# Whole head groups between scores, router scores in PSUM, the last states folded by GpSimd, and a router chain placed one step later

**Profile.** One profiled execution on the slowest core, in us unless ns is written; L12 is line 12 of the kernel. 1 busy time (PEld: TensorE's weight loads), 2 busy tenths in 40 slices (PEclk: granted clock), 3 DMA queues, 4 the chain that ended last, 5 costly groups with the idle time before them and its releaser, 6 DMA issues.

```text
span 241.4 us, 3529 instructions; the slowest of 8 cores (238.5 to 241.4 us)
## 1 busy us (share of the span) xinstructions
PE 192.8 (80%) x1266; PEld 130.3 (54%) x1266; DVE 178.7 (74%) x311; ACT 160.1 (66%) x249; POOL 130.0 (54%) x163
## 2 busy tenths in 40 slices
PE   6979687778754999979996556699867889889993
PEld 6847433345422459857864212543365648776871
DVE  4578899999999947894788873775563479686660
ACT  6279979995645325754653889998379984655451
POOL 4593999889975625997593306400001016553461
PEclk9997979999997699999999555999979999999998
DMA  5719993600000570007000000000000017002900
GB/s 117 197 14 190 291 310 88 271 0 0 3 0 3 108 240 0 3 3 230 35 0 3 0 1 0 1 3 0 0 0 3 1 33 233 0 3 41 241 6 22
DMA packets 7075, 16.24 MB, mean 67 GB/s; under 512 B 1185, under 2 KB 3090, under 8 KB 7058
## 3 DMA queue, kind: packets, MB, share of 16 engines
q1 hardware_dynamic: 7058, 16.02, 24.2%
HBM read 15.66 MB, written 0.36 MB: 66 GB/s over the span
## 4 chain that ended last, share of the span: by engine, by line
PE 35%; DVE 28%; ACT 13%; issue 9%; DMA 8%; POOL 4%; POOLq 1%; SPq 0%; DVEq 0%; ACTq 0%
PE pair L830 10%; DVE m_h L577 8%; PE pair L1207 5%; DMA m_b_sb<-b_rows 4%; PE bank L845 4%; PE bank L416 4%; ACT a_d L1189 3%; ACT a_d L1194 3%; DVE m_hc L584 3%; DMA e_c<-mix 3%; PE bank L1161 2%; PE bank L347 2%; DVE e_cu L931 2%; DVE a_d L1169 2%; ACT a_d L1185 2%
## 5 line engine op out<-in xcount | busy, mean ns | idle before, releaser
L905 POOL TENSOR_TENSOR e_h_lo<-e_h,e_h_hi 128x512 f16<-128x512 f32 (+1 forms) x36 | 40.0, 1114 | 44.9 <-ACT e_h_hi L885 44.9
L338 POOL TENSOR_TENSOR m_h<-m_b_sb,m_dx 128x512 f32<-128x512 f32 x30 | 39.7, 1350 | 7.2 <-DMA m_b_sb<-b_rows 3.8
L830 PE MATMUL pair<-e_x_hi,ew_gate_up_hi 128*128 128x256 f16 x136 | 37.2, 273 | 1.6 <-DVE e_h L917 0.8
L830 PE MATMUL pair<-e_x_hi,ew_gate_up_lo 128*128 128x256 f16 x136 | 37.1, 273 | 0.0
L830 PE MATMUL pair<-e_x_lo,ew_gate_up_hi 128*128 128x256 f16 x136 | 37.1, 273 | 0.0
L416 PE MATMUL bank<-m_hc,const_ident 128*128 128x512 f32 x64 | 33.3, 649 | 0.0
L577 DVE TENSOR_TENSOR_SCAN m_h<-pair,m_h 128x1024 f32<-128x1024 f32 x14 | 31.9, 2281 | 0.9 <-POOL m_h L338 0.9
L492 ACT ACTIVATE pair<-m_delta,mw_small 128x255 f32<-128x255 f32 x56 | 23.2, 461 | 7.9 <-DVE m_h L577 7.9
L879 ACT ACTIVATE pair<-pair 128x512 f32<-128x512 f32 x23 | 13.4, 581 | 16.9 <-PE pair L830 16.8
L885 ACT ACTIVATE e_h_hi<-e_h 128x512 f16<-128x512 f32 (+1 forms) x36 | 21.6, 600 | 3.2 <-DVE e_h L934 2.7
L1169 DVE TENSOR_SCALAR a_d<-bank 128x512 f32<-128x512 f32 x24 | 16.1, 687 | 10.0 <-PE bank L1161 8.2
(11 more groups left out here) (244 smaller groups left out, 425.8 us busy)
## 6 DMA issues: line engine op xcount, KB each, us to landing
e_c<-mix SPq DMA_DIRECT2D x13, 512.0 KB, 7.4
m_b_sb<-b_rows SPq DMA_DIRECT2D x7, 512.0 KB, 7.3
ew_raw_gate_up<-w_gate_up SPq DMA_DIRECT2D x4, 512.0 KB, 9.9
ew_raw_down<-w_down SPq DMA_DIRECT2D x2, 384.0 KB, 14.0
ew_raw_down<-w_down SPq DMA_DIRECT2D x1, 320.0 KB, 14.2
own_x<-x SPq DMA_DIRECT2D x2, 128.0 KB, 3.2
mw_in_w<-w_in_w SPq DMA_DIRECT2D x1, 256.0 KB, 3.6
m_b_sb<-b_rows SPq DMA_DIRECT2D x1, 256.0 KB, 6.5
```

The costliest lines, as they stand in the source:

```text
L338: ins = self.nc.gpsimd.tensor_tensor(self.h[:, pair % 4, :, c], self.b_sb[:, 2 * m:2 * m + 2], self.dx[:, b, c:c + 1].to_broadcast([P, 2, ...
L830: ins = self.nc.tensor.matmul(bank[:, k * T:(k + 1) * T], w[:, e, side], x[:, b], start=(i == 0), stop=(i == 2))
L905: self.nc.gpsimd.tensor_tensor(self.h_lo[:, k, own], self.h[:, k, own], self.h_hi[:, k, own], ALU.subtract).then_inc(self.s["h_lo_ready"], 1)
```

**Old kernel.**

| | us |
|---|---|
| median of 3 runs (lowest to highest) | 243.62 (242.97 to 244.04) |
| time of the profiled execution | 243.15 |
| its span on the slowest core | 241.4 |
| spans of the 8 cores | 238.5 to 241.4 |

**Task.**

```python
x = x + mamba(layernorm(x))
x = x + experts(layernorm(x))
x = x + attention(layernorm(x))
x = x + experts(layernorm(x))

def mamba(x):
    h = x * rsqrt(mean(x * x) + 1e-6) * rms_w
    x1, g = split(h @ in_W + in_b)                    # 256 channels each
    x1 = silu(causal_conv(x1, conv_w) + conv_b)       # 4 taps
    delta, B, C = split(x1 @ dbc_W + dbc_b)           # 16 states
    delta = softplus(delta @ dup_W + dup_b)
    state[t] = exp(delta * A) * state[t-1] + delta * B * x1
    y = sum over the states of state * C
    return (silu(g) * y) @ out_W + out_b + x

def experts(x):                                       # 16 experts, 8 chosen, and 1 shared
    scores = sigmoid(x @ gate_w.T)
    inds = top_k(scores + expert_bias, 8)
    share = scores[inds] / sum(scores[inds]) * 2.826
    return sum over e of share[e] * ((silu(x @ wg[e]) * (x @ wu[e])) @ wd[e]) + shared expert

def attention(x):                                     # 16 heads of 8 channels
    Q, K, V, G = split(x @ W_in.T + b_in)
    dist = sqrt(max(q2 + k2 - 2 * Q @ K.T, 0))
    w = (1e-4 + dist) ** -2
    return x + (G * ((w / (1e-4 + sum(w))) @ V)) @ W_out.T + b_out
```

**Modification.** It consists of these parts:

- While SECOND's scores run, FIRST's weighted sums are issued as three groups of four heads (behind heads 5, 9 and 13) and no longer as twelve single heads; SECOND's scores rotate over four PSUM banks where there were three.
- The router's scores and the chosen scores live in PSUM where they lived in SBUF. FIRST's three parts of the choice stand together, ahead of one multiplication in the scans, and its later steps move up with them.
- GpSimd adds the two states of each of the last two pairs, and TensorE adds one tile for each pair where it added two.
- In the expert steps of FIRST the end of SECOND's Mamba block and its router come later by up to a step, and the order of GpSimd's small pieces of work follows.
- In FIRST's attention front ScalarE casts the upper halves of queries and keys, which VectorE did, and VectorE sums the squares ahead of the lower halves. While FIRST's scores run, the last two expert products and the transposition stand two or three heads later, and VectorE's update stands behind head 14 where it stood behind head 12.

```diff
         if m == PAIRS - 1:
+            ins.then_inc(self.s["y_ready"], 1)
+
+    def fold_states(self, g, pair):
+
+        g.eng.wait_ge(self.s["hc_ready"], pair + 1)
+        n0, n1 = (self.hc[:, pair % 2, n] for n in range(2))
+        self.nc.gpsimd.tensor_tensor(n0, n0, n1, ALU.add).then_inc(self.s["folded"], 1)
+
+    def add_folded(self, t, pair):
+
+        t.eng.wait_ge(self.s["folded"], t.next(self.s["folded"]))
+        last = pair % PAIRS == PAIRS - 1
+        ins = self.nc.tensor.matmul(self.y_ps[:], self.k.ident[:], self.hc[:, pair % 2, 0].rearrange("p c t -> p (c t)"), start=False, stop=last)
+        if last:
             ins.then_inc(self.s["y_ready"], 1)
 
     def project_out(self, t, b):

...
-        self.th, self.score, self.sel, self.left, self.chosen, self.comb = (
-            sb(n, [P, TT, 3 * NE if n == "comb" else NE]) for n in ("th", "score", "sel", "left", "chosen", "comb"))
+        self.sel, self.left, self.comb = (sb(n, [P, TT, 3 * NE if n == "comb" else NE]) for n in ("sel", "left", "comb"))
+        self.score, self.chosen = (t_ps[:, k * TT * NE:(k + 1) * TT * NE].rearrange("p (a e) -> p a e", a=TT) for k in (1, 2))
         self.top, self.total = sb("top", [P, TT, TOPK]), sb("total", [P, 2, TT])
         self.cT = sb("cT", [NE, T])
         self.c16 = sb("c16", [3 * NE, T], FP16)
...
-        self.nc.scalar.activation(self.th[:].rearrange("p a e -> p (a e)"), self.t_ps[:, 0:TT * NE], ACT.Exp if by_exp else ACT.Tanh,
+        self.nc.scalar.activation(self.t_ps[:, TT * NE:2 * TT * NE], self.t_ps[:, 0:TT * NE], ACT.Exp if by_exp else ACT.Tanh,
                                   scale=-1.0 / W_SCALE if by_exp else 0.5 / W_SCALE).then_inc(self.s["th_ready"], 1)
 
     def upper_c(self, a, j):
...
 
-        nc, th, score, sel, left, chosen, total = self.nc, self.th, self.score, self.sel, self.left, self.chosen, self.total
+        nc, score, sel, left, chosen, total = self.nc, self.score, self.sel, self.left, self.chosen, self.total
         if part == 0:
             v.eng.wait_ge(self.s["th_ready"], v.next(self.s["th_ready"]))
...
-                v.link(nc.vector.reciprocal(score[:], th[:]))
+                v.link(nc.vector.tensor_scalar(score, score, 1.0, None, ALU.add))
+                v.link(nc.vector.reciprocal(score, score))
             else:
-                v.link(nc.vector.tensor_scalar(score[:], th[:], 1.0, 0.5, ALU.add, ALU.mult))
+                v.link(nc.vector.tensor_scalar(score, score, 1.0, 0.5, ALU.add, ALU.mult))
             bias = self.ew.bias[:].rearrange("p (o e) -> p o e", o=1).to_broadcast([P, TT, NE])
-            v.link(nc.vector.tensor_tensor(sel[:], score[:], bias, ALU.add))
+            v.link(nc.vector.tensor_tensor(sel[:], score, bias, ALU.add))
             for tt in range(TT):
                 ins = nc.vector.max(self.top[:, tt], sel[:, tt])
             v.link(ins)
...
 
+    def upper_on_scalar(self, a, b):
+        a.eng.wait_ge(self.s["qkvg_ready"], b + 1)
+        for side in range(2):
+            self.nc.scalar.activation(self.qk[:, :, side, :, 0:DH], self.by_head(b, side), ACT.Copy).then_inc(self.s["hi_ready"], 1)
+
     def lower(self, v, b):
 
         nc, qk = self.nc, self.qk

...
             nc.vector.tensor_tensor(qk[:, :, side, :, at:at + DH], self.by_head(b, side), qk[:, :, side, :, 0:DH], ALU.subtract)
 
+    def sum_squares(self, v, b):
+        v.eng.wait_ge(self.s["sq_ready"], v.next(self.s["sq_ready"]))
+        v.link(self.nc.vector.tensor_reduce(self.norms[:, 0], self.square[:].rearrange("p a (h d) -> p a h d", d=DH), AX.X, ALU.add))
+
     def squared_norms(self, v, b):
 
         nc, qk, norms = self.nc, self.qk, self.norms
-        v.eng.wait_ge(self.s["sq_ready"], v.next(self.s["sq_ready"]))
-        v.link(nc.vector.tensor_reduce(norms[:, 0], self.square[:].rearrange("p a (h d) -> p a h d", d=DH), AX.X, ALU.add))
         v.link(nc.vector.tensor_scalar(norms[:, 1], norms[:, 0], -0.5, None, ALU.mult))
         for side, at in ((0, 24), (1, 26)):
             ins = nc.vector.tensor_copy(qk[:, :, side, :, at], norms[:, 1, :, side * NH:(side + 1) * NH])

...
-        attention = Attention(nc, ctx, ctx, x_sb, aw, k, score_banks=((bank[5], bank[7], bank[2], bank[0]), (bank[5], bank[7], bank[4])), front_banks=((bank[5], bank[7]), (bank[2], bank[3])),
+        attention = Attention(nc, ctx, ctx, x_sb, aw, k, score_banks=((bank[5], bank[7], bank[2], bank[0]), (bank[5], bank[7], bank[4], bank[2])), front_banks=((bank[5], bank[7]), (bank[2], bank[3])),
                               av_banks=(bank[0:2], (bank[5], bank[7])), tail_banks=((bank[2], bank[3]), (bank[5], bank[7])))
...
                     mamba.add_bias(g, SECOND)
                 if b == SECOND and m in (4, 5):
                     ew.lower_on_pool(g, 2, m - 4)
+                if b == SECOND and m == 4:
+                    experts.make_pick(g)
                 if b == SECOND and m in (6, 7):
                     for half in range(2):
                         ew.lower_on_pool(g, m, half)
-            for half in range(2):
-                ew.lower_on_pool(g, 4, half)
+            ew.lower_on_pool(g, 4, 0)
+            for pair in (NB * PAIRS - 2, NB * PAIRS - 1):
+                mamba.fold_states(g, pair)
             for j in range(NB):
                 for s in range(STEPS):
+                    if j == 0 and s == 2:
+                        experts.norm_for_scalar(g)
                     experts.lower_h(g, j, s)
                     if j == 0 and s == 0:
-                        ew.lower_on_pool(g, 5, 0)
-                    if j == 0 and s == 1:
-                        experts.norm_for_scalar(g)
-                    if j == 0 and s == 2:
-                        ew.lower_on_pool(g, 5, 1)
-                    if j == 0 and s == 3:
-                        experts.make_pick(g)
-                    if j == 0 and s == 5:
+                        ew.lower_on_pool(g, 4, 1)
+                    if j == 0 and s in (1, 3):
+                        ew.lower_on_pool(g, 5, s // 2)
+                    if j == 1 and s == 0:
                         for piece in range(PIECES):
                             ew.wait_lowered(g, piece)
                         g.eng.wait_ge(mamba.s["o_ready"], NB)
                         attention.fixed_queries(g)
-                    if j == 0 and s == 7:
+                    if j == 1 and s == 1:
                         attention.fixed_values(g)
-                    if j == 1 and s == 1:
                         attention.norm(g, FIRST)
                     if j == 1 and s == 3:
...
                 if b == SECOND and m == 2:
                     t.eng.wait_ge(mamba.s["rows_ready"], NB)
                     experts.transpose_x(t)
-                if b == SECOND and m == 4:
+                if b == SECOND and m == 3:
+                    mamba.stay_busy(t, 8, mamba.t2)
                     experts.transpose_comb(t)
                 if pair < NB * PAIRS - 2:
                     t.eng.wait_ge(mamba.s["hc_ready"], pair + 1)
...
                     mamba.stay_busy(t, 2, mamba.t2)
             t.eng.wait_ge(mamba.s["scanned"], NB * PAIRS)
             for s in range(STEPS):
-                experts.tensor_step(t, 0, s)
+                experts.up(t, 0, s)
                 if s == 1:
-                    mamba.add_states(t, NB * PAIRS - 2)
-                    mamba.add_states(t, NB * PAIRS - 1)
+                    mamba.add_folded(t, NB * PAIRS - 2)
                 if s == 2:
+                    mamba.add_folded(t, NB * PAIRS - 1)
+                if s == 5:
+                    experts.transpose_x(t)
+                if s == 6:
+                    experts.route(t, 1)
+                if s == 8:
+                    experts.transpose_comb(t)
+                experts.down_late(t, 0, s)
+                if s == 3:
                     t.eng.wait_ge(mamba.s["gate_ready"], NB)
                     mamba.project_out(t, SECOND)
-                if s == 4:
-                    experts.transpose_x(t)
-                if s == 5:
-                    experts.route(t, 1)
-                if s == 7:
-                    experts.transpose_comb(t)
             for s in range(STEPS):
                 if experts.picked(1, s):
                     experts.pick_c(t, 1, s)
...
             attention.transpose_qk(t, FIRST)
             for h in range(NH):
                 attention.score(t, FIRST, h)
-                if h == 4:
+                if h == 7:
                     experts.down(t, 1, STEPS - 2)
-                if h == 9:
+                if h == 10:
                     experts.down(t, 1, STEPS - 1)
-                if h == 11:
+                if h == 13:
                     experts.transpose_y(t, 1)
...
             attention.weigh(t, FIRST, 0)
             for h in range(NH):
                 attention.score(t, SECOND, h)
-                if 1 <= h <= 12:
-                    attention.weigh_head(t, FIRST, h + 3)
+                if h in (5, 9, 13):
```

(74 more changed lines are left out.)

**Forecast.** The prediction took VectorE to bound the scans, TensorE the expert steps, PE then ScalarE the attention; 2 + 1.8 + 1.2 + 0.5 + 5.2 = 10.7 us, less some for new waits, 10 us: 233.6 us, range 228.5 to 241.

**After the run.** The edit saved 6.4% of the run time.

The changed kernel takes 228.2 us (median; 243.7 us before), a ratio of 0.936 with a 95% interval of 0.932 to 0.940. That is 15.5 us less, where 10 us less was predicted and 228.5 us was the lower end of the range. One of the four executions behind the median ran in a slower state of the chip (240.6 us); the ratio leaves it out.

A forecast was written before the change was run, and what follows sets the result against it.

The forecast's parts named there:

- Weighted sums in groups: SECOND's scores: four heads cost TensorE about what one does, so ScalarE's waits ahead of its last two roots go, 5.2 us.
- Scores in PSUM: Router's choice in the VectorE-bound scans: two or three small operations shorten from 1.15 to 0.19 us each, about 2 us.
- The later router chain: Expert steps: moving it by a step gives at most the 2 us TensorE idles from 98 to 121 us; counted zero.
- Folding the last states: Last two pairs of states: half of TensorE's 3.60 us goes, 1.8 us; GpSimd has time for the two additions.
- Attention front: FIRST's front: ScalarE takes VectorE's 2.36 us of upper halves, about 1.2 us; later expert products free first scores, 0.5 us.
- The discount of 0.7 us for new waits: Whole kernel: of the summed 10.7 us some is lost in new waits, leaving 10 us.
- The forecast way to a slower time: SECOND's scores: TensorE's clock falls, taking back 5.2 us; later router chain delays second batch's steps; about 246 us, chance 0.06.

**Why the prediction was wrong.**

The kernel became 15.5 us faster, from 243.7 to 228.2 us, where 10 us and at most 15.1 us had been forecast. The direction and the largest term were right; what failed was the size of the terms ahead of the attention. Up to FIRST's update by the experts the forecast counted 3.8 us (2 for the router's scores in PSUM, 1.8 for the folded states, zero for the later router chain), and the lead grew by 7.6 us there. From that update to the end of SECOND's roots it counted 6.9 us, and 7.5 us came.

**Main cause.** Two of the parts carry most of it. Put alone into the old kernel, the router's scores in PSUM and the weighted sums in whole head groups gave 230.9 us, 13.1 us less. In that run FIRST's update by the experts, which lies ahead of the grouped sums, came 5.8 us earlier than before, and ScalarE's table load behind SECOND's roots 11.9 us earlier; so the PSUM scores gave about 5.8 us and the grouping about 6.1 us.

**Weighted sums in groups: 5.2 us predicted, 5.9 us measured.** The step said that TensorE, with a single head at about the price of four (1.05 and 1.09 us), held up the distances, and that the end gains what ScalarE waits ahead of its last two roots. With single heads put back the changed kernel took 234.1 us, and ScalarE waited 3.29 and 1.89 us there again; with groups it waits 0.20 and 0.48 us. This step held. The Trainium skill, "TensorE: Matmul & The Clock Gate", section "Part 3: Packing small matmuls — row/col tiling", says that matmuls in different tile positions run concurrently; the trace agrees with 16 instructions in 1.09 us beside 4 in 1.05 us.

**Scores in PSUM: 2 us predicted, 3.3 us in the scans and 5.8 us up to the experts' update.** This is the step that failed most. It counted two or three small operations, and five became short: 4.22 us fell to 0.94 us, the two that form the shares (0.57 and 0.95 us to 0.19 and 0.18 us) among them. They write SBUF, but read the chosen scores from PSUM. The second batch's choice was priced at nothing. There two operations of 0.77 and 1.17 us became 0.19 and 0.20 us. And the step stopped at VectorE, though TensorE waited for the choice and VectorE for TensorE. In the changed kernel, with its own order of the choice, the scores put back into SBUF cost 2.3 us, so the 5.8 us belong to the old order.

**TensorE's clock in the scans: not in the sum, about 2 us.** TensorE waited 3.00 us for the router's choice; behind it the granted clock was 0.50, the lower of its two levels (1.2 of 2.4 GHz), from 76 to 79 us, and 0.53 up to 83 us, and four state products took 3.57 us, which take 1.88 us at full speed. VectorE's last multiplications waited for them. With a faster choice the wait fell to 0.89 us in the kernel with the two parts alone and to 0.16 us in the changed one, and the clock behind it stayed at 1.00. That the clock is a cause of its own was shown by twelve idle products in the old kernel's gap: they took it to 241.2 us, 2.6 us less, with the choice as slow as before. On the slowest core the way from the last scan to the gated output fell from 10.15 to 8.0 us by them, and by the two parts alone to the same 8.0 us. The table of stretches had the clock of 0.88 from 78 to 98 us, and the prediction used the clock only as a danger.

**The later router chain: counted as zero, about 1.6 us with the rest of the new order.** The step allowed it at most 2 us and counted zero without saying why. From the gated output to FIRST's update the kernel with the two parts alone took 24.5 us and the changed kernel 22.2 us, while the gated output itself stood 0.6 us later behind the last scan (8.6 against 8.0 us). The later router chain, GpSimd's new order and the folding all lie in this stretch; which of them gives the 1.6 us was not tried, except that the folding alone is worth nothing in the times.

**Folding the last states: 1.8 us predicted, nothing measured.** Without the folding the changed kernel took 228.3 us, against 228.2 us. The TensorE time that it saves is real, 3.60 us against 1.12 and 1.02 us, and the end doesn't get it. One limit is seen in the changed kernel: the sum ends at 84.89 us and the gated output starts at 85.40 us, behind other work of VectorE, so the last 0.5 us of the saving have no use. What takes back the rest was not settled.

**Attention front: 1.7 us predicted, about 0.9 us measured.** With the front and the order of FIRST's scores put back the changed kernel took 229.1 us. The two terms came out the other way round in the traces. The casts, for which 1.2 us were counted, gave 0.3 us: ScalarE took over those that had cost VectorE 2.36 us, but VectorE's later operations then ran beside GpSimd's work, and two casts of 128x32 took 1.22 us in place of 0.32 us. The later expert products and update, for which 0.5 us were counted, gave 2.0 us. SECOND's scores then took 0.9 us more and gave part of it back.

**The discount of 0.7 us for new waits** has its like in those 0.9 us. The forecast way to a slower time began as told: the clock in SECOND's scores fell from 1.00 to 0.74, and a group of four heads took up to 1.96 us. It cost at most these 0.9 us, since the stage took 9.5 us where ScalarE's own work in it takes 8.6 us.

**What is left open.** Undone one at a time, the grouping, the PSUM scores, the front and the folding cost 5.9, 2.3, 0.9 and 0.1 us, 9.2 us of 15.5. They don't add up because the parts overlap: with the scores back in SBUF the changed kernel still took 8.6 us from the last scan to the gated output, where the old kernel took 10.15 us. That its idle products ahead of the transposition and its order of the choice keep this part of the gain is likely and was not shown. From the two-part kernel to the changed one there are 2.6 us; the traces put about 1.6 us of them into the new order ahead of FIRST's update and 1.4 us into the front. The later router chain, the idle products, GpSimd's new order and the fourth score bank were not tried by themselves in the changed kernel.

**What to carry to other kernels.**

Look at small operations of VectorE that last several times as long in one place as in another, and hold their ends against GpSimd's: where they end together, put an operand into PSUM or move one of the two. When a stage gets a shorter wait, price what the waiting engine does next as well, TensorE's clock above all: here the gap slowed the work behind it, and that work held up VectorE in turn. Issue small products that occupy different columns of TensorE back to back, since here a group of four cost about what one of them cost. Compare the same stretches in several traces: here most of them came out alike to some hundredths of a microsecond where the kernels were alike, and so they split a gain that the times alone could not.

**What the runs showed of the hardware.**

Some of VectorE's operations on SBUF tiles alone lasted until GpSimd's running operation ended: an addition of a constant took 0.85 us to 67.82 us beside an end at 67.78, and an addition of two tiles 0.70 us to 68.94 beside 68.89. The same operations with a source in PSUM took 0.18 to 0.20 us while GpSimd was busy. Not every operation was held up: a reciprocal from SBUF to SBUF beside the same work of GpSimd took 0.35 us, and 0.37 us in PSUM. The Trainium skill, "SBUF — State Buffer", section "SBUF: two separate sides", says that GpSimd and a VectorE operation that uses both ports, or that has two SBUF inputs while GpSimd's operation reads SBUF, exclude each other for a whole instruction; the trace agrees by these ends.

The clock's fall behind a wait was the other surprise: 3.00 us of waiting, then products at half speed (3.57 against 1.88 us), and 2.6 us of the kernel's time from filling it. A wait alone doesn't tell when it falls: in the same execution of the kernel before, a wait of about 3 us (2.96 to 3.01) just ahead of that one was followed by state products of 1.88 us on three of the eight cores and of 2.66 to 3.48 us on the other five.
